# A two-layer image kernel: the next image's statistics taken inside the heads stage, scaling moved behind the transform, one store put first, one square root moved

**Profiler page.** One profiled execution on the slowest core, in us unless ns is written; L12 is line 12 of the kernel. 1 busy time (PEld: TensorE's weight loads), 2 busy tenths in 40 slices (PEclk: granted clock), 3 DMA queues, 4 the chain that ended last, 5 costly groups with the idle time before them and its releaser, 6 DMA issues. The chain is left out here.

```text
span 26835.1 us, 331358 instructions
## 1 busy us (share of the span) xinstructions
PE 23722.8 (88%) x109025; PEld 14215.5 (53%) x109025; DVE 20128.5 (75%) x23537; ACT 13455.4 (50%) x19447; POOL 12334.4 (46%) x4613
## 2 busy tenths in 40 slices
PE   6888989889898898988988888888888888888888
PEld 4776867768677676876633333333333333333333
DVE  3563636547365463645699999999999999999999
ACT  1313223131221313213277777777777777777777
POOL 0000000000000000000099999999999999999998
PEclk7998989989898998989999999999999999999999
DMA  1121121211202112021244444444444444444444
GB/s 53 50 76 61 33 65 39 76 61 43 65 32 72 61 57 69 25 66 57 75 178 166 190 166 174 183 166 191 169 170 183 169 190 166 169 188 168 189 167 163
DMA packets 816247, 3111.99 MB, mean 116 GB/s; under 512 B 61865, under 2 KB 325434, under 8 KB 530362
## 3 DMA queue, kind: packets, MB, share of 16 engines
q1 hardware_dynamic: 815802, 3106.12, 31.1%
HBM read 2813.61 MB, written 292.30 MB: 116 GB/s over the span
## 5 line engine op out<-in xcount | busy, mean ns | idle before, releaser
L2185 POOL TENSOR_TENSOR hid<-hid,bc 128x2048 f32<-128x2048 f32 x2048 | 7809.9, 3813 | 920.3 <-DVE carry L2091 905.5
L1854 PE MATMUL yp<-hid,ident 128*128 128x512 f32 x16384 | 7356.1, 598 | 446.2 <-POOL hid L2185 446.1
L2159 POOL TENSOR_SCALAR_AFFINE_SELECT ident<-ident 128x128 f32<-128x128 f32 x1 | 0.3, 293 | 13325.0 <-DVE ident L2044 13325.0
L1854 PEld LDWEIGHTS yp<-hid,ident 128*128 128x128 f32 x16384 | 3044.1, 190 | 4651.5 <-issue 3963.1
L2077 DVE TENSOR_TENSOR_SCAN hid<-da,carry,t 128x512 f32<-128x512 f32 x3968 | 4858.2, 1266 | 110.9 <-DVE carry L2091 6.2
L2083 DVE TENSOR_TENSOR_SCAN hid<-t,carry,hid 128x512 f32<-128x512 f32 x3968 | 4829.1, 1259 | 12.6 <-ACT t L1925 11.5
L2178 POOL TENSOR_TENSOR hid<-bc,du 128x1024 f32<-128x1024 f32 x2048 | 4094.8, 1999 | 194.3 <-PE yp L1854 167.0
L1084 PE MATMUL bk<-region 128*128 128x256 f16 (+2 forms) x32688 | 3946.4, 279 | 24.6 <-ACT region L1383 19.1
L1084 PEld LDWEIGHTS bk<-region 128*128 128x128 f16 (+2 forms) x32688 | 3399.4, 119 | 604.0 <-issue 175.8
L1925 ACT ACTIVATE t<-delta,v_a 128x512 f32<-128x512 f32 x4096 | 2659.5, 681 | 1577.5 <-DVE hid L2083 1574.4
L1810 PE MATMUL pj<-xn,w_x 128*128 128x512 f32 x4096 | 2376.9, 734 | 1053.1 <-ACT xn L1950 1005.2
(11 more groups left out here) (275 smaller groups left out, 24106.7 us busy)
## 6 DMA issues: line engine op xcount, KB each, us to landing
bc<-bc_rows SPq DMA_DIRECT2D x1024, 2048.0 KB, 7.2
work<-in_shift_d SPq DMA_DIRECT2D x256, 512.0 KB, 3.5
xpad<-in_x SPq DMA_DIRECT2D x32, 2048.0 KB, 18.9
work<-in_x SPq DMA_DIRECT2D x128, 512.0 KB, 4.8
gated<-work SPq DMA_DIRECT2D x256, 256.0 KB, 2.2
region<-gated SPq DMA_DIRECT2D x256, 256.0 KB, 2.8
region<-heads SPq DMA_DIRECT2D x256, 256.0 KB, 3.0
region<-in_x SPq DMA_DIRECT2D x256, 256.0 KB, 3.6
```

The costliest lines, as they stand in the source:

```text
L1854: m = nc.tensor.matmul(yp[:, h, :], ident[:, :], hid[:, k % 4, n, :], start=False, stop=(g == G - 1 and n == 3), skip_group_check=True)
L2185: nc.gpsimd.tensor_tensor(hid[:, k % 4, :, :], hid[:, k % 4, :, :], bc[:, g, 1, :, :], ALU.mult).then_inc(s_hc.sem, 1)
```

**Starting point.**

| what | value |
|---|---|
| profiled execution | 26836.9 us, its span 26835.1 us |
| PE / DVE / ACT busy in the whole span | 23722.8 / 20128.5 / 13455.4 us |
| second image, 1850.0 to 1903.8 us | PE busy 2.39, DVE 27.81, ACT 0.20 us; DMA share 0.73; PE clock 0.50 |
| transform stage, 1903.8 to 2000.0 us | PE busy 88.89, DVE 46.77, ACT 47.00 us |
| distance of two DVE copies in that stage where nothing else is due (1912.44 and 1915.06 us) | 2.62 us |
| heads stage, 2330 to 2520 us | PE busy 159.43, DVE 97.68, ACT 132.05 us |
| matmuls of one heads chunk (L1207, then L1084) | 0.66 and 4.54 us |
| root (ACT, L1383, region<-work) / sum of squares (DVE, L811) / statistics of one 128x512 chunk (DVE, L1000) | 1.10 / 0.68 / 0.69 us |
| store of the heads: 3072 KB and 5120 KB | 8.7 and 21.2 us to landing |
| load of 1920 KB of kernels | 16.1 us to landing |

**Computes.**

```python
x = x + fssa(gn(x), ...)                 # gn: group norm, 32 groups of 4 channels, over all pixels

def fssa(x, ...):
    xf = fft2(x)
    qf = xf.reshape(b, 8, 16, h * w)     # 8 heads of 16 channels
    qn = l2norm(qf)
    attn_f = einsum('bhcn,bhdn->bhcd', qn, qn) * temp_f
    attn_f = complex(softmax(attn_f.real), softmax(attn_f.imag))
    out_f = abs(ifft2(einsum('bhcd,bhdn->bhcn', attn_f, qf)))      # "heads"
    g = sigmoid(conv1x1(relu(bn(conv1x1(xf.real)))))
    out_f_l = abs(ifft2(g * xf))                                   # "gated"
    # q, k, v: 1x1 then grouped 3x3 and 5x5; q, k only for a 16 x 16 attention per head
    attn_s = softmax(einsum(l2norm(q_s), l2norm(k_s)) * temp_s)
    out_s, out_s_l = attn_s @ v_s, [conv3x3(x), conv5x5(x)]
    return conv1x1([out_f, out_f_l]) + conv1x1([out_s, out_s_l])
```

**Modification.**

- The statistics of image b+1 are taken in the heads stage of image b: each of its 32 chunks loads 4 image rows (256 KB) and DVE takes `bn_stats` of them. The rest of that group norm is spread over the v taps and the first output pair of image b. For image 0 the 32 chunks are loaded and taken ahead of the loop.
- `xh` is no longer normalised. DVE multiplies by the channel's scale as it copies the spectra out of PSUM, the real one too (ACT did that copy); the mean enters as one addition at frequency 0.
- SyncE issues the loads of image b+1 (`columns` 0 and 1, then `xpad`) once the last output points are formed and the last chunk's loads are issued; the last `x1` store and the store of its statistics are issued behind them.
- The heads are stored in three parts with the place of the 5x5 kernels first, and those kernels are loaded first; the 3x3 kernels have a semaphore of their own.
- In the heads stage ACT takes the root of chunk kk-3 at the head of chunk kk; it was that of kk-2 at the end. The loop over pairs of chunks starts two chunks later on ACT.
- The loop over images covers seven, the last one is written out once more. `gated` and `heads` in memory hold one image.

```diff
-            with dve.Fori(0, B) as b:
+            def next_rows(e, kk, par):
+                dve.wait_ge(sxs[par], e * (8 * NK) + (kk - par) * 8 + 16)
+                V.bn_stats(next_stats[:, bass.ds(kk, 1), :], xs[par]).then_inc(s_st.sem, 1)
...
+            for kk in range(NK):
+                next_rows(0, kk, kk % 2)
+            for step in (norm_mean, norm_var, norm_root, norm_diagonals, norm_rows):
+                step(0)
+
+            def image(b, more):
...
                 dve.wait_ge(s_gst, b * 16 + 16)
-                for i in range(4):
-                    dve.wait_ge(sxp[i], b * 16 + 16)
-                    for r in range(8):
-                        h = 2 + 32 * i + 4 * r
-                        V.bn_stats(stats[:, 8 * i + r, :], xpad[:, h:h + 4, 2:2 + P]).then_inc(v.sem, 1)
...
-                group_norm("gn", stats[:, :, :])
...
-                    V.tensor_copy(XI[:, 4 * t:4 * t + 4, :], spectrum[:, :, 0:U64]).then_inc(s_xi.sem, 1)
-
-                def columns(i):
-                    dve.wait_ge(sxh[i % 2], b * 128 + 32 * (i // 2) + 32)
-                    t_ = xh[:, i % 2, :, :]
-                    link(V.tensor_tensor(t_, t_, rows[:, 16 * i:16 * i + 16].unsqueeze(2).broadcast_to([P, 16, P]), ALU.mult))
-                    V.tensor_tensor(t_, t_, rows[:, P + 16 * i:P + 16 * i + 16].unsqueeze(2).broadcast_to([P, 16, P]), ALU.add).then_inc(s_xhn.sem, 1)
...
+                def xr_copy(t):
+                    spectrum = bk[2 + t % 2][:, 0:4 * HALF].rearrange("p (c u) -> p c u", u=HALF)
+                    scale = rows[:, 4 * t:4 * t + 4]
+                    V.tensor_tensor(XLAST[:, 0, 4 * t:4 * t + 4], spectrum[:, :, U64], scale, ALU.mult)
+                    V.tensor_tensor(XR[:, 4 * t:4 * t + 4, :], spectrum[:, :, 0:U64], scale.unsqueeze(2).broadcast_to([P, 4, U64]), ALU.mult).then_inc(s_xr.sem, 1)
+
+                for t in range(NK):
+                    xi_copy(t)
+                    xr_copy(t)
...
                     if not (isinstance(kk, int) and kk < 2):
                         add_squares(kk - 2)
+                    if more:
+                        next_rows(b + 1, kk, par)
...
         @block.sync
...
+            def start(e):
+                for i in range(2):
+                    columns(e, i)
                 for i in range(4):
-                    sp.dma_start(xpad[:, 2 + 32 * i:34 + 32 * i, 2:2 + P], x[bass.ds(b, 1), :, 32 * i:32 * i + 32, :].rearrange("a c h w -> (a c) h w")).then_inc(sxp[i], 16)
+                    sp.dma_start(xpad[:, 2 + 32 * i:34 + 32 * i, 2:2 + P], x[bass.ds(e, 1), :, 32 * i:32 * i + 32, :].rearrange("a c h w -> (a c) h w")).then_inc(sxp[i], 16)
+
+            for kk in range(NK):
+                next_rows(0, kk, kk % 2)
+            sp.wait_ge(s_edge, 4)
+            start(0)
...
                 sp.wait_ge(s_of.sem, s_of.at(b, NK))
-                for i, (c0, c1) in enumerate(((0, kept[2]), (kept[2], HW))):
+                for i, (c0, c1) in enumerate(((kept[1], kept[2]), (0, kept[1]), (kept[2], HW))):
...
                 sp.wait_ge(s_ofst[0], b * 16 + 16)
-                sp.dma_start(WA, wts[:, kept[0]:kept[1]]).then_inc(s_wl, 16)
                 sp.dma_start(WB, wts[:, kept[1]:kept[2]]).then_inc(s_wl, 16)
                 sp.wait_ge(s_ofst[1], b * 16 + 16)
+                sp.dma_start(WA, wts[:, kept[0]:kept[1]]).then_inc(s_wla, 16)
+                sp.wait_ge(s_ofst[2], b * 16 + 16)
...
                 chunk_loop(sp, body)
+                if more:
+                    sp.wait_ge(s_pf.sem, s_pf.at(b, NJ))
+                    sp.wait_ge(s_lf.sem, s_lf.at(b, NJ))
+                    start(b + 1)
                 sp.wait_ge(v.sem, v.at(b, LINKS))
                 store(NK - 1, 1)
                 sp.dma_start(gn2[bass.ds(b, 1), :, :].rearrange("a c n -> (a c) n"), col(4, 2)).then_inc(s_gst, 16)
...
         @block.scalar
...
                 def body(kk, par):
+                    if not (isinstance(kk, int) and kk < 3):
+                        root(kk - 3)
                     if not (isinstance(kk, int) and kk == NK - 1):
                         take_rows(kk + 1)
...
                         squares(kk - 2, par)
-                        root(kk - 2)
...
-                rows_loop(act, body)
+                rows_loop(act, body, 2)
+                root(NK - 3)
```

More of the change, by code:

```diff
@@ L193, in layer0 @@
         norms = sb("norms", [P, 2, 33])
+        next_stats = sb("next_stats", [P, 32, 6])
+        rows = sb("norm_rows", [P, 256])
         wk = lambda o, n: work[:, o:o + n]
@@ L201, in layer0 @@
         Yb = wk(4096, 1024).rearrange("p (s c w) -> p s c w", s=2, w=P)
-        rows = wk(6144, 256)
+        xs = [wk(5120 + 512 * i, 512) for i in range(2)]
         diag = wk(9960, 256)
@@ L529, in layer0 @@
         s_x1st = [sem(f"s_x1_stored_{i}") for i in range(2)]
-        s_wl = sem("s_qk_kernels_loaded")
+        s_wl = sem("s_k5_kernels_loaded")
+        s_wla = sem("s_k3_kernels_loaded")
         s_vl = sem("s_v_kernels_loaded")
         s_gst = sem("s_gn_stored")
-        LINKS = 130
+        LINKS = 78
         v = count("s_dve_link", LINKS)
-        a = count("s_act_small", 7)
-        m_ = count("s_pe_small", 13)
+        a = count("s_act_small", 6)
+        m_ = count("s_pe_small", 10)
         s_xn = count("s_x_normalised", 4)
-        s_xhn = count("s_columns_normalised", 8)
         s_s1 = count("s_stage1", NK)
@@ L541, in layer0 @@
         s_s2 = count("s_stage2", NK)
-        s_xr = count("s_real_copied", NK)
+        s_xr = count("s_real_copied", NK + 1)
         s_xi = count("s_imag_copied", NK)
@@ L597, in layer0 @@
         s_kl = [sem(f"s_shift_loaded_{i}") for i in range(2)]
-        s_ofst = [sem(f"s_heads_stored_{i}") for i in range(2)]
+        s_ofst = [sem(f"s_heads_stored_{i}") for i in range(3)]
         sof = [sem(f"s_heads_chunk_{i}") for i in range(2)]
@@ L602, in layer0 @@
         s_bn = count("s_x1_stats", NK)
+        s_st = count("s_next_image_stats", NK)
+        s_nv = count("s_next_norm_link", 12)
+        s_np = count("s_next_norm_pe", 3)
+        s_na = count("s_next_norm_root", 1)
+        sxs = [sem(f"s_next_rows_{i}") for i in range(2)]
         s_edge = sem("s_edges_cleared")
@@ L624, in chunk_loop, with rows_loop @@
             body(NK - 1, 1, 4)
[L626 to L629, removed]
+        def rows_loop(eng, body, peeled=1):
+            for i in range(peeled):
+                body(2 * i, 0)
+                body(2 * i + 1, 1)
+            with eng.Fori(peeled, NK // 2 - 1) as i:
                 body(i * 2, 0)
@@ L645, in layer0 @@
         col = lambda i, n=1: small[:, i:i + n]
+        ncol = lambda i, n=1: small[:, 52 + i:52 + i + n]
         xview = lambda b: x[bass.ds(b, 1), :, :, :]
@@ L659, in _, with norm_steps, norm_mean, norm_var @@
                 dve.wait_ge(s_edge, n0[0])
-            with dve.Fori(0, B) as b:
+            def next_rows(e, kk, par):
+                dve.wait_ge(sxs[par], e * (8 * NK) + (kk - par) * 8 + 16)
+                V.bn_stats(next_stats[:, bass.ds(kk, 1), :], xs[par]).then_inc(s_st.sem, 1)
+            def norm_steps(e, n_, *ops):
+                for op in ops:
+                    n_ += 1
+                    op().then_inc(s_nv.sem, 1)
+                    dve.wait_ge(s_nv.sem, s_nv.at(e, n_))
+            def norm_mean(e):
+                dve.wait_ge(s_st.sem, s_st.at(e, NK))
+                V.memset(ncol(6), 0.0)
+                norm_steps(e, 0, lambda: V.bn_aggr(ncol(0, 2), next_stats[:, :, :]))
+            def norm_var(e):
+                dve.wait_ge(s_np.sem, s_np.at(e, 1))
+                norm_steps(e, 1, lambda: V.tensor_tensor(ncol(2), ncol(0), bk[4][:, 0:1], ALU.subtract),
+                           lambda: V.tensor_tensor(ncol(3), ncol(2), ncol(2), ALU.mult),
+                           lambda: V.tensor_tensor(ncol(3), ncol(3), ncol(1), ALU.add),
+                           lambda: V.tensor_copy(ncol(7), bk[4][:, 0:1]))
+            def norm_root(e):
+                dve.wait_ge(s_np.sem, s_np.at(e, 2))
+                norm_steps(e, 5, lambda: V.tensor_scalar(ncol(6), bk[4][:, 1:2], 1e-5, None, ALU.add))
+            def norm_diagonals(e):
+                dve.wait_ge(s_na.sem, s_na.at(e, 1))
+                norm_steps(e, 6, lambda: V.reciprocal(ncol(4), ncol(6)),
+                           lambda: V.tensor_tensor(ncol(5), ncol(7), ncol(4), ALU.mult),
+                           lambda: V.tensor_scalar(ncol(5), ncol(5), -1.0, None, ALU.mult),
+                           lambda: V.tensor_scalar(diag[:, 0:P], k["eye"], ncol(4), None, ALU.mult),
+                           lambda: V.tensor_scalar(diag[:, P:], k["eye"], ncol(5), None, ALU.mult))
+            def norm_rows(e):
+                dve.wait_ge(s_np.sem, s_np.at(e, 3))
+                norm_steps(e, 11, lambda: V.tensor_copy(rows[:, :], bk[7][:, 256:512]))
+            for kk in range(NK):
[3 more added lines that the diff above has]
+            def image(b, more):
```

(120 more changed lines are left out.)

20 lines of the change are left out of this document (5 added, 15 removed).

**Outcome.** Faster: a run takes 1.7% less time than it did.

The kernel takes 26376.05 us (median of 4 runs, 26374.79 to 26379.63) against 26835.2 us (4 runs, 26832.95 to 26845.95): a ratio of 0.9828, 95% interval 0.9811 to 0.9845, so 459 us less. The prediction had 26540 us with a range of 26430 to 26660 us: the direction was right, the gain of 294 us was far too small.

A forecast was written before the change was run, and what follows sets the result against it. The prediction took the kernel to be bound by waits, not work, where the change acts. Seven images gaining 46 us each (322 us), image 0 gaining 17 and losing 45, gave net 294 us less: 26540 us, range 26430 to 26660 us.

The forecast's parts named there:

- the step that failed: Heads stage: of two 1.28 us table loads per two chunks one stays; gain 1.0 us per pair, 14 us per image.
- the forecast's own limit of 5.2 us of matmuls per chunk: Heads stage: TensorE's 5.2 us per chunk becomes the near limit once one table load goes.
- a pass that begins with the root: ScalarE's heads loop: same order of work, only the loop's edge moves, so one table load serves a pass.
- The statistics in the heads stage: Heads stage: the added statistics, 0.69 us, fit into DVE's idle time.
- The turn between images: Between images: loads start near 1836 us, TensorE near 1850, ending near 1968 instead of 1999; 31 us less.
- the small store: Between images: statistics store queued behind 10 MB of loads, put at about 1883 us; DVE's first copy waits for it.
- the 5 us of stalls: Between images, after the small store: added to TensorE's 30 remaining steps of 2.62 us.
- The first image: Image 0: 32 small loads take some 75 us instead of 48, third column block queues behind xpad; 45 us more.
- The 5x5 kernels first: Heads to convolutions: 5x5 kernels no longer wait for the 3x3 ones; convolutions start 3 us sooner.
- the spread norm: Group norm spread over image b's later work: adds 2 us per image.
- A heads chunk 1 us longer: Slower side: extra load and statistics lengthen every heads chunk, late store eats most between-image gain; about 26960 us.
- the small store would not be held up: Faster alternative between images: statistics store not delayed behind the loads; time near 26440 us.

**Why the prediction was wrong on the size.**

The main cause of the measured gain is two parts of nearly equal weight. Half comes from the loop of the heads stage, which lost every table load of ScalarE (the rows ACT_TABLE_LOAD): the eight heads stages take 223.7 us less, and with only this part taken back the kernel took 26605.85 us instead of 26376.05 us, 230 us more. The other half comes from the turn between images, where the load, statistics and normalisation of the next image no longer stand between the last output and the first transform: from the aggregate of the last output's statistics to the next heads stage the seven images take 249.4 us less, and the first image loses 18.9 us of that. This half is read from the start times of the two traces; all the parts outside the heads loop together are shown by the same run, which is still 219.7 us faster than the kernel before beside it.

- **Heads stage, the step that failed.** The prediction said that of two table loads of 1.28 us in two chunks one stays, took 1.0 us per two chunks, and came to 14 us per image, 112 us in all. No load stays, two chunks take 10.10 us instead of 12.19, and the stage is 28.0 us shorter in the mean. This one term is 112 of the 165 us that were missed. The mechanism (ScalarE's table loads on the path from sum to copies) was right; how many of them go was not.
- **The other end was not priced.** With both loads gone, the forecast's own limit of 5.2 us of matmuls per chunk gives 12.19 - 10.4 = 1.79 us per pass, 25 us for the 14 passes of an image. The whole sum would then have been near 26450 us, inside the stated range but still above the 26376.05 us measured: a chunk takes 5.05 us and not 5.2, and the turn between images and the first image, below, add the rest.
- **Why no load stays.** The prediction put the lost load down to a pass that begins with the root. It is the written-out start: with ScalarE's loop begun two chunks later and nothing else changed, the kernel before took 26615.31 us instead of 26825.56 us and had 40 table loads in the first layer instead of 256. With the root put back at the end and the longer start kept, the changed kernel took 26365.4 us, the same as with the root at the head. Before, the loop was entered two chunks in, before any root of the image had run, and each pass of two chunks loaded a table at its head and one ahead of its first root. Now the root has run ahead of the loop, one load of 1.28 us is left in a heads stage (28 before), and copies and squares go on without a load behind a root. That the table at the loop's entry matching the one at its end is what spares the loads is the reading that fits all the kernels run; how the loads are placed was not looked at itself. The Trainium skill, "ScalarE activation tables: per-element evaluation and per-set limits", section "Table sets in the compiler and the runtime", says that the back end places table loads per block. The traces do not settle what that means for a loop: a pass had two loads before and has none now.
- **What a load costs.** The page "ScalarE: Activation LUTs" of the Trainium skill, section "What ACT_TABLE_LOAD costs", has 1283 ns for the load and some 1380 ns for a drain. Every load here measured 1283 ns, and in the kernel before no idle time stands between the root, the load and the next copy, so no drain is seen. Two fewer of them shortened two chunks by 2.09 us, less than their own 2.57 us, as TensorE's own work took over as the limit. The measurement decides. The rows, from the kernel before:

```profile
2409.20 1.10 ACT L1383 ACTIVATE region<-work 128x512 f32 x1 [1.68 <-DVE work L811]
2410.32 1.28 ACT L1383 ACT_TABLE_LOAD   x1
2411.61 0.63 ACT L1383 ACTIVATE work<-xpad 128x512 f32 x1
```

- **The statistics in the heads stage.** The prediction had them fit into VectorE's idle time, and they did. With the table loads gone, the eight stages took 1401.3 us without them (the kernel before with only the longer start) and 1402.2 and 1406.1 us with them (root at the end and at the head); with the old loop they took 1640.0 us with them and 1629.8 us without.
- **The turn between images.** The prediction had TensorE restart near 1850 us, 3.6 us after the aggregate, but VectorE held by the small store (1 KB, the last image's statistics) behind 10 MB of loads until about 1883 us, 36.6 us after the aggregate, and a gain of 31 us. The hold-up came as said: the first copy was 35.6 us after the aggregate, and VectorE had waited 31.48 us for that store. TensorE restarted 9.1 us after the aggregate and then stood for VectorE. The gain was 36.4 us in the second image: from the first copy at 1868.84 us to the last at 1949.08 us are 80.2 us, so of the 5 us of stalls that were added to 30 steps of 2.62 us only 1.6 us came. (The forecast's terms add up to 1966.6 us, which it wrote as 1968.) Over seven images the turn gave 249.4 us instead of 217, 32 us of the miss. The Trainium skill, "DMA: Bandwidth & Descriptors", section "Queues, rings and completion order", says that each DMA engine takes the descriptors of a ring in their order; the trace agrees with the small store behind the loads: issued at 1860.85 us, it landed 8 us later, although it carries 1 KB. Most of its delay lay ahead of that issue, as SyncE was held for 24.91 us in issuing the `xpad` loads and for 6.77 us in the store before it.
- **The first image.** The prediction had 32 small loads at some 75 us and a loss of 45 us with the wait for the third block of columns. They took 53.7 us, 1.7 us each, and the heads stage began 18.9 us later than before: 26 us of the miss. The wait for the block was there (12.7 us).
- **The 5x5 kernels first, the spread norm.** 3 us an image were forecast for the one, 24 us in all, and -2 us for the other, -14 us in all; over the layer the two stretches show 16.6 and -11.0 us. Together they take 5 us off the miss. In the kernel before with only the longer start, which has no spread norm, the second stretch was 6.9 us longer too, so how much of the 11.0 us is the norm stays open.
- **The named ways past the likeliest case.** A heads chunk 1 us longer, to 26960 us, did not come: it got about 1.0 us shorter. That the small store would not be held up, at 26440 us, did not come either. What made the time leave the range was the table load that was said to stay.

Over the whole layer the parts are 249.4 + 223.7 + 16.6 - 11.0 - 18.9 = 459.8 us beside 459 us between the medians.

**What to carry to other kernels.**

Count ScalarE's table loads in a loop from the trace before reasoning about its order, and ask which functions have run when the loop is entered: one more written-out pass removed 216 loads and 210 us in the kernel before and 240 us in the changed one, while the move of the root added nothing to it. When a term of the sum hangs on how many events of a pass go, price each count; pricing one of two loads as staying is how this range came to miss. And when loads are moved ahead, look for the small transfer that is now issued behind them and for who waits on it: 1 KB held TensorE for 18.7 us in the second image, and moving VectorE's wait for it to just before the second group norm of the image gave only some 10 us an image (26300.23 us for the kernel), since the next transfer of the same queue was late as well.

**What was not expected of the hardware.**

- 256 KB loads with only two buffers were issued at 1.7 us each (32 in 53.7 us), though the median from issue to landing is 2.7 us over the kernel. That is 8 MB in 53.7 us, where the four 2 MB loads of the kernel before took 35 us.
- After a stand-still TensorE's first work is slow. In the kernel after, eight matmul records of 260 columns took 3.40 us behind an idle stretch of 18.73 us, and 1.89 us in the steps that follow. The windows view has the granted clock at 0.54 from 1869 to 1873 us and 1.00 from 1873 to 1890 us:

```profile
1869.00:1873.00 4.00, 3.21 (x8) 2.63 (x9) 1.54 (x8) 0.00 (x0) 0.00 (x0) 0.54 0.14 40
1873.00:1890.00 17.00, 17.00 (x107) 15.63 (x107) 6.26 (x28) 7.28 (x8) 0.00 (x0) 1.00 0.22 63
```

With the small store's wait moved late, an idle stretch of only 5.79 us was followed by the same drop: 0.52 of full speed (near the 1.2 GHz level) from 1874 to 1880 us, where it had been 1.00 from 1853 to 1869 us. Its two groups of matmuls took 2.08 and 3.36 us instead of 1.05 and 1.89 us. So of 18.2 us won at the first copy, 5.8 us went into the new stand and 2.5 us into the slower work behind it. At the last copy of a spectrum 8.9 us are left in this image (106.9 us from the aggregate instead of 115.8), beside 10 us in the mean.
